# The last causal attention: the causal border moves from TensorE's products to VectorE

## The edit

`maximum` and `scores` lose the product that adds the border. VectorE's maximum of a piece on the diagonal becomes one combined instruction, which adds an SBUF table (`barrier`: zeros, with the border in its last 128 columns), writes the sum back to PSUM and takes the maximum; pieces off the diagonal keep the plain reduction. The signs of the maxima are turned afterwards. Before each exponential VectorE takes the minimum of the tile's diagonal block in PSUM and a table `allowed`, and ScalarE waits for it. These instructions stand in VectorE's list ahead of the pieces that lie beside the same tile.

```diff
@@ natural
-                last = mm(to, qh[0:KSPLIT, held(g, h), r * P:(r + 1) * P], kh[0:KSPLIT, held(g, h), c0 * P:c1 * P],
-                          start=True, stop=True)
-                if c1 == r + 1:
-                    last = mm(to[:, (c1 - c0 - 1) * P:(c1 - c0) * P], identb[:], later[:], start=False, stop=True,
-                              skip_group_check=True)
-                last.then_inc(nat_in_psum, 1)
+                mm(to, qh[0:KSPLIT, held(g, h), r * P:(r + 1) * P], kh[0:KSPLIT, held(g, h), c0 * P:c1 * P],
+                   start=True, stop=True).then_inc(nat_in_psum, 1)
@@ scores
-                    if at == 0:
-                        last = mm(slot(t)[:, 0:P], later[:], identb[:], start=False, stop=True, skip_group_check=True)
@@ maximum, and what is new beside it
-                v.tensor_reduce(to, ps[:, (6 + m % 2) * BANK:(6 + m % 2) * BANK + (c1 - c0) * P], AX.X, ALU.max,
-                                negate=True).then_inc(nat_read, 1)
+                score = ps[:, (6 + m % 2) * BANK:(6 + m % 2) * BANK + (c1 - c0) * P]
+                if c1 == r + 1:
+                    v.tensor_tensor_reduce(score, score, barrier[:, BANK - (c1 - c0) * P:BANK], 1.0, LOWEST, ALU.add, ALU.max,
+                                           to).then_inc(nat_read, 1)
+                else:
+                    v.tensor_reduce(to, score, AX.X, ALU.max).then_inc(nat_read, 1)
+
+            def mask(g, c, h):
+                t = tile_no(g, c, h)
+                dve.wait_ge(tile_in_psum, t + 1)
+                diagonal = slot(t)[:, 0:P]
+                v.tensor_tensor(diagonal, diagonal, allowed[:], ALU.min).then_inc(masked, 1)
 
             for g in range(GROUPS):
-                for n in range(QUAD * UNITS):
-                    maximum(g, n)
+                n = 0
+                for c in range(J):
+                    for h in range(QUAD):
+                        if g >= 2:
+                            mask(g - 2, c, h)
+                        for _ in range(BESIDE[c]):
+                            maximum(g, n)
+                            n += 1
...
+            for g in range(GROUPS - 2, GROUPS):
+                for c in range(J):
+                    for h in range(QUAD):
+                        mask(g, c, h)
@@ exp
+                act.wait_ge(masked, (g * J + c) * QUAD + h + 1)
                 nc.scalar.activation(pT[:, c % 2, h, 0:wide(c)], slot(t)[:, 0:wide(c)], ACT.Exp).then_inc(tile_read, 1)
```

More of the change, by code:

```diff
@@ L43 @@
 RING = 3
+LOWEST = -3.0e38
 class Chain:
@@ L1277, in attend_causal @@
     accS = k.sb("accS", [P, T])
+    barrier = k.sb("barrier", [P, BANK])
+    allowed = k.sb("allowed", [P, P])
     loaded = S("loaded")
@@ L1283, in attend_causal @@
     weighed, acc_cleared, acc_copied = S("weighed"), S("acc_cleared"), S("acc_copied")
+    barrier_ready, masked = S("barrier_ready"), S("masked")
     loads = [(identb[:], k.dram["identb"]), (later[:], k.dram["later"]), (gather[:], k.dram["gather"]),
-             (kh[KSPLIT:FULL, :, :], k.dram["ones"])]
+             (kh[KSPLIT:FULL, :, :], k.dram["ones"]), (allowed[:], k.dram["allowed"])]
     acc = ps[:, 4 * BANK:6 * BANK]
@@ L1443, in _ @@
             v.memset(acc, 0.0).then_inc(acc_cleared, 1)
+            v.memset(barrier[:], 0.0).then_inc(barrier_ready, 1)
+            dve.wait_ge(loaded, 16 * len(loads))
+            dve.wait_ge(barrier_ready, 1)
+            v.tensor_copy(barrier[:, BANK - P:BANK], later[:]).then_inc(barrier_ready, 1)
+            dve.wait_ge(barrier_ready, 2)
             def maximum(g, n):
@@ L1451, in maximum @@
                 dve.wait_ge(nat_in_psum, m + 1)
-                v.tensor_reduce(to, ps[:, (6 + m % 2) * BANK:(6 + m % 2) * BANK + (c1 - c0) * P], AX.X, ALU.max,
-                                negate=True).then_inc(nat_read, 1)
-            for g in range(GROUPS):
-                for n in range(QUAD * UNITS):
-                    maximum(g, n)
+                score = ps[:, (6 + m % 2) * BANK:(6 + m % 2) * BANK + (c1 - c0) * P]
[9 more added lines that the diff above has]
+                v.tensor_tensor(diagonal, diagonal, allowed[:], ALU.min).then_inc(masked, 1)
+            for g in range(GROUPS):
+                n = 0
[6 more added lines that the diff above has]
+                            n += 1
                 dve.wait_ge(nat_read, (g + 1) * QUAD * UNITS)
-                link(v.tensor_tensor(best[:, g % 2, :, J // 2:J], best[:, g % 2, :, J // 2:J], second[:], ALU.min))
+                link(v.tensor_tensor(best[:, g % 2, :, J // 2:J], best[:, g % 2, :, J // 2:J], second[:], ALU.max))
                 mine = best[:, g % 2].rearrange("p h r -> p r h")
@@ L1462, in _ @@
                     dve.wait_ge(tile_read, rows_no(g - 2) + 1)
-                link(v.tensor_copy(shift[:, g % 2, :, :, 0], mine))
-                v.tensor_tensor(shift[:, g % 2, :, :, 1], mine, shift[:, g % 2, :, :, 0], ALU.subtract).then_inc(shift_ready, 1)
+                link(v.tensor_scalar(shift[:, g % 2, :, :, 0], mine, -1.0, None, ALU.mult))
+                v.scalar_tensor_tensor(shift[:, g % 2, :, :, 1], mine, -1.0, shift[:, g % 2, :, :, 0], ALU.mult,
+                                       ALU.subtract).then_inc(shift_ready, 1)
+            for g in range(GROUPS - 2, GROUPS):
+                for c in range(J):
+                    for h in range(QUAD):
+                        mask(g, c, h)
         @block.scalar
@@ L2228, in constants @@
     c["later"] = np.where(np.arange(P)[None, :] > np.arange(P)[:, None], NEG, 0.0).astype(bf16)
+    c["allowed"] = np.where(np.arange(P)[None, :] >= np.arange(P)[:, None], 3.0e38, NEG).astype(np.float32)
     def parts(a):
```

## What the kernel has to compute

```python
def _L1_attn_b_ref(x, W_qkv, W_out):
    B, S, D = x.shape
    head_dim = W_qkv.shape[-1] // 3
    qkv = jnp.einsum('bsd,ndh->bnsh', x, W_qkv)
    q, k, v = jnp.split(qkv, 3, axis=-1)
    scale = jnp.asarray(1.0 / np.sqrt(head_dim), dtype=x.dtype)
    attn = jnp.einsum('bnqh,bnkh->bnqk', q, k) * scale
    mask = jnp.asarray(-10000000000.0, dtype=x.dtype) * (1.0 - jnp.tril(jnp.ones((S, S), dtype=x.dtype)))
    attn = jax.nn.softmax(attn + mask, axis=-1)
    out = jnp.einsum('bnqk,bnkh->bnqh', attn, v)
    out = out.reshape(B, -1, S)
    return jnp.einsum('bds,nhd->bsd', out, W_out)
...
x = x + _L1_attn_b_ref(_layernorm(x, axis=-1), L1_attn_b_W_qkv, L1_attn_b_W_out)
```

## Where the time went without the edit

| what | value |
|---|---|
| median of three runs | 4610.85 us |
| the profiled execution's own time | 4611.64 us |
| its span | 4609.5 us |
| mean granted TensorE clock, share of full speed | 0.744 |
| TensorE matmuls busy, whole span | 2915.0 us (63%) |
| VectorE busy, whole span | 3186.8 us (69%) |
| ScalarE busy, whole span | 2267.2 us (49%) |
| `attend_causal`, first product to the end of the tiles | about 3824 to 4475 us |

### Its profile

One profiled execution on the slowest core, in us unless ns is written; L12 is line 12 of the kernel. 1 busy time (PEld: TensorE's weight loads), 2 busy tenths in 40 slices (PEclk: granted clock), 3 DMA queues, 4 the chain that ended last, 5 costly groups with the idle time before them and its releaser, 6 DMA issues. The chain is left out here.

```text
span 4609.5 us, 55629 instructions
## 1 busy us (share of the span) xinstructions
PE 2915.0 (63%) x14961; PEld 1541.1 (33%) x14961; DVE 3186.8 (69%) x7515; ACT 2267.2 (49%) x5558; POOL 1566.5 (34%) x3718
## 2 busy tenths in 40 slices
PE   3544466666544442666666676666666746999986
PEld 1233222322223230333334333433333422444433
DVE  4667697888977685777777777777774465666624
ACT  1111333343412114777777777777774211555553
POOL 0000173554620003665666656666663010000000
PEclk8767787888877665666666666666766765999987
DMA  1000000000000000000000000000000012222200
GB/s 46 0 0 0 14 0 0 0 0 0 0 0 0 16 24 22 15 15 15 17 16 15 15 16 17 15 15 16 18 12 24 2 49 50 32 32 32 32 1 20
DMA packets 60396, 71.20 MB, mean 15 GB/s; under 512 B 29396, under 2 KB 32788, under 8 KB 59796
## 3 DMA queue, kind: packets, MB, share of 16 engines
q1 hardware_dynamic: 60024, 67.32, 6.7%
HBM read 52.05 MB, written 14.68 MB: 14 GB/s over the span
## 5 line engine op out<-in xcount | busy, mean ns | idle before, releaser
L1963 ACT ACTIVATE unused<-score,point 128x256 uint8<-128x256 f32 (+7 forms) x1152 | 680.6, 593 | 18.2 <-POOL point L1688 17.9
L1974 ACT ACTIVATE pT<-banks 128x512 f32<-128x512 f32 (+3 forms) x768 | 365.0, 477 | 376.2 <-PE banks L1769 375.2
L767 POOL TENSOR_TENSOR gain<-du,b_now 128x1024 f32<-128x1024 f32 x128 | 413.0, 3246 | 215.6 <-DVE state L820 133.6
L129 POOL TENSOR_TENSOR rstd<-vare,minus_half 128x8 f32<-128x8 f32 x36 | 59.0, 1639 | 1184.3 <-DVE vare L121 1184.3
L919 PE MATMUL banks<-seen,ident 128*128 128x512 f32 x512 | 310.6, 740 | 208.2 <-DVE seen L826 208.2
L1832 DVE TENSOR_SCALAR_CACHE_REDUCE score<-banks 128x256 f32<-128x256 f32 (+3 forms) x992 | 424.8, 450 | 17.4 <-PE banks L1739 14.9
L1700 POOL TENSOR_TENSOR below<-score,pen 128x256 f32<-128x256 f32 (+7 forms) x512 | 421.0, 845 | 36.7 <-DVE pen L1862 24.6
L820 DVE TENSOR_TENSOR_SCAN state<-decay,gain 128x1024 f32<-128x1024 f32 x128 | 406.9, 3218 | 24.5 <-POOL gain L767 12.0
L1473 ACT ACTIVATE pT<-banks 128x256 f32<-128x256 f32 (+7 forms) x512 | 325.2, 651 | 195.8 <-PE banks L1382 119.8
L1452 DVE TENSOR_REDUCE best<-banks 128x1 f32<-128x512 f32 (+3 forms) x512 | 289.3, 587 | 190.7 <-PE banks L1354 94.7
L1766 PE MATMUL banks<-qh,kh 86*128 86x512 bf16 (+3 forms) x768 | 325.5, 425 | 138.8 <-ACT rows L1983 99.5
(11 more groups left out here) (326 smaller groups left out, 6532.9 us busy)
## 6 DMA issues: line engine op xcount, KB each, us to landing
qh<-q_parts SPq DMA_DIRECT2D x576, 16.0 KB
kh<-k_parts SPq DMA_DIRECT2D x576, 16.0 KB
qh<-q_parts SPq DMA_DIRECT2D x144, 64.0 KB
kh<-k_parts SPq DMA_DIRECT2D x144, 64.0 KB
q_parts<-qs SPq DMA_DIRECT2D x8, 768.0 KB, 3.8
k_parts<-ks SPq DMA_DIRECT2D x4, 768.0 KB, 3.8
pair_sums<-sums_now SPq DMA_DIRECT2D x64, 36.0 KB, 1.5
sums<-pair_sums SPq DMA_DIRECT2D x1, 2304.0 KB, 10.0
```

The lines of the kernel that those rows point to most:

```text
L767: nc.gpsimd.tensor_tensor(gain[:, c, :], du[:, c, :], b_now[:, slot, :], ALU.mult).then_inc(gain_ready, 1)
L1963: last = nc.scalar.activation(unused[:, at], score[i % BUFFERS][:, at], ACT.Sign, bias=bias[:, r:r + 1], accum_out=signs[:, i % CLASSES, r ...
L1974: nc.scalar.activation(pT[:, pT_at[u]:pT_at[u] + q1 - q0], slot(t)[:, 0:q1 - q0], ACT.Exp, scale=1.0 / SHRINK).then_inc(tile_read, 1)
```

## Measured

Run time went up by 3.6%.

The changed kernel took 4777.6 us (median of six runs, 4757.59 to 4801.32) where the kernel before took 4609.86 us (six runs, 4607.99 to 4613.65). The ratio is 1.0363, 95% interval 1.0324 to 1.0402: 168 us slower. The runs of the changed kernel also lie further apart, 43.7 us against 5.7 us. The profiled execution took 4801.32 us, with a span of 4799.2 us, 189.7 us above that of before.

The account below looks back on a forecast made before the run. TensorE set the pace before; VectorE was to become the bound after. Fourteen groups at 4 us more gave 56 us, less about 10 for the start and last groups: +46, 4657 us; predicted 4655, range 4590 to 4715.

Parts of the forecast that it names:

- a further loss: Where TensorE is less busy, waiting for VectorE, the granted clock may fall (0.78 at 33.45 of 40 us busy); unpriced.
- VectorE becomes the bound: In the steady attention groups VectorE replaces TensorE as bound; a group takes about 42 us, 4 more, 14 groups 56 us.
- forecast to rise from 25.4 to 37.3 us: VectorE's work per group: 25.4 us, plus 9.3 for minima and 2.6 for accumulator reads, nearly the old period.
- A minimum was put at 290 ns: Each group's 32 new VectorE minima on 128x128 of PSUM cost what the like product does, 9.3 us together.
- the prediction's case for the other side: Reads overlap, minima take 0.24 us, VectorE's idle time absorbs both; about half TensorE's saving remains: near 4580 us; faster: 0.2.
- not 80: Combined maximum on VectorE costs a plain one plus up to 0.08 us to read the accumulator, 2.6 us a group.
- the 4 to 5 us allowed: VectorE's remaining idle time per group, starved by only two natural buffers while TensorE weighs or turns rows; an estimate.
- TensorE was to give up 3.8 us a group: In each steady group TensorE loses 64 border products at 0.06 us each and then needs 31.3 us.
- the 10 us counted back for the start and the last groups: The half-clock start and the two last groups, without pieces, lose border products and get back about 10 us.

Follow-up runs that it names:

- The two halves of the change: Against the changed kernel: minima dropped and tiles' border product kept, 4614.16 us; or natural pieces' border product and plain maximum kept, 4709.24 us.

## Review

### Why the prediction was wrong

The direction was right, the size was not: +46 us was predicted, with 4715 as the upper bound, and +168 was measured, 4777.6 us. The main cause of the measured outcome is that TensorE lost its full clock, because border products went and VectorE's new work came at the same time. From 4000 to 4400 us the granted clock was 1.00 in the kernel before and 0.67 to 0.70 in the changed one. With the products left out and VectorE's work as before it was 0.95 to 0.97. With both border products put back and all of VectorE's new work kept it was 0.95 to 0.98, and the time fell from 4777.6 to 4694.8 us, though TensorE had 1024 products more. So about 83 of the 168 us come with the lost clock. The other 85 are VectorE's: 46 by the load of its new instructions and 39 by the tie between tile, minimum and exponential.

- The prediction named the fall of the clock as a further loss and said that its upper bound covers it. This is the step that failed. The fall was no term of the sum, and no price was set on it; it took about 83 us. Without it the kernel took 4694.8 us, inside the range. One group took 37.7 us before, at a clock of 1.00, and 51.2 in the changed kernel, at 0.65 and 0.69 in its two parts; the part with two pieces beside each tile went from 26.3 to 33.3 us, with TensorE busy for 30.8 of them, and with the products back it took 26.6. The condition named was wrong too. The prediction tied a lower clock to a less busy TensorE, by a row with 33.45 of 40 us busy at 0.78. But the changed kernel's TensorE was busy for 91 of 100 us at 0.67, and with the products back for 87 of 100 at 0.98.
- "VectorE becomes the bound", four us a group. The new work on VectorE, with the products in place and no tile waiting for a minimum, took 4655.4 us, close to the forecast of 4655. The agreement is luck in part, because the terms were off. VectorE's work was forecast to rise from 25.4 to 37.3 us in a group; in one group of each kernel it rose from 24.8 to 33.3. A minimum was put at 290 ns and is recorded with 313, but the instruction behind it starts after 0.24 us in the changed kernel's timeline, the pitch that the prediction's case for the other side gave it. Accumulator reads take 141 ns each, not 80, but the next instruction is recorded as starting with them; a combined maximum of 512 takes 704 ns beside 686. The idle time beside the work was larger than the 4 to 5 us allowed: with the products in place and the minima aside, VectorE was busy for 75.5 of 100 us, and three groups in a row took 40.8 to 42.4 us each, so about 10 us of a group were idle.
- The sum left out the way from the scores over the minimum to the exponential and on to the two slots. Between 3895 and 4420 us ScalarE waited 234.8 us for minima, where it had waited 169.5 us for products. Making the minima on another table unties both VectorE from the tile and the exponential from VectorE. It took the time from 4777.6 to 4739.6 us, and with the products in place from 4694.8 to 4655.4: 38 and 39 us. A small part of that is the price of a minimum, 284 ns on the other table beside 313; the two waits were not taken apart.
- TensorE was to give up 3.8 us a group. Leaving all border products out and giving VectorE nothing changed nothing: 4608.9 beside 4610.5 us, ratio 0.9997 (0.9987 to 1.0007). The reading that TensorE's 92% busy time at full clock sets the pace was wrong in its consequence: of one group's two parts one became 0.7 us shorter and one 0.6 longer, the latter at a clock of 0.88. So there was nothing to win by this change, not even in the case that was called the strongest way to the other side. Nor did the 10 us counted back for the start and the last groups come: in the changed kernel it took 193.6 us from the last joining of maxima to the end of the span, where it had taken 184.8, and with the products left out and nothing on VectorE 181.9.

The Trainium skill, page "TensorE: Matmul & The Clock Gate", section "What's actually happening", puts it that the default state is throttled and activity releases it. The runs agree in direction: with VectorE's new work, 1024 more products brought the clock from 0.67 to 0.70 up to 0.95 to 0.98. The same page's section "HAM oscillation — how this bites in real kernels" describes a kernel that keeps falling back to half clock because each of its tiles waits for a transfer. The changed kernel also shows both levels within one group (0.50 and 1.00 in windows of 3 us). That its waits for VectorE bring the falls about is not shown. In one place TensorE is recorded as busy throughout for 6 us while the clock goes from 1.00 to 0.53, and with the products back it is busy for only 1.84 of 3.00 us at a clock of 1.00.

What stays open: what exactly makes the clock fall, and which property of the products keeps it up. The two halves of the change lose 4 and 99 us alone and 168 together, so the loss is no sum of the halves. Where within a group the products are needed was not tried, nor whether other products would serve as well.

### What to carry to other kernels

Before work is moved off TensorE, leave it out altogether, with nothing in its place, and see whether the time falls. Here that one run shows that there was nothing to gain. And when another engine is put between the scores and their reader, price three things apart: its load, the longer chain, and TensorE's clock. Read the granted clock beside the busy time, because the busy time alone (91 of 100 us at 0.67, 92 at 1.00) looks the same.

### What the runs showed of the hardware

Products that only repeat a border already applied made the kernel 83 us faster, with the granted clock near 1.00 where it was near 0.67. The effect of the products depends on the rest: leaving them out changes the time by -2 us when VectorE has its old work, and by +84 and +83 when it has the new. The changed kernel's runs lay 43.7 us apart, those of the kernel before 5.7. A low clock alone does not make a kernel repeat badly: with the minima on their own table, at a clock of 0.69 to 0.70, four runs lay 4.4 us apart.
